# Row numbers first, a short warm-up, a new order at both ends, and transposed vectors held vector by vector

## The chip, the cores and the metric

The kernel runs on one core of a Trainium2 chip. The metric is the device time of one execution in microseconds (us); for a kernel it is the median of its runs. The kernel before takes 112.33 us (three runs: 112.3, 112.33 and 113.02).

## The reference

For each of 512 samples there are 27 vectors of 128 numbers (float32): one dense vector, and one row from each of 26 tables, picked by the sample's row number in that table (`ids`, 512 x 26). Ten tables are small (1,000 or 1,250 rows); the others have 1,250 to 125,000 rows. The reference computes

```
all_vecs = concat([dense, e_0 .. e_25])                 # 512 x 27 x 128
inter    = einsum('bnd,bmd->bnm', all_vecs, all_vecs)   # 512 x 27 x 27
z        = concat([dense, upper triangle of inter])     # 128 + 351 numbers
h        = concat([z, dense])                           # 607 numbers
h        = relu(h @ W_top1 + b_top1)                    # 512
h        = relu(h @ W_top2 + b_top2)                    # 256
y        = h @ W_top3                                   # 1
```

## The kernel before, in words

All five engines run streams written out by hand, and semaphores tie them together; within an engine the order is the order of the code. The 512 samples are four blocks t = 0 to 3 of 128 samples (T = 4). The transposed vectors are in `VT` (line 138): on the partitions the 128 components, behind them, for each of the 512 samples, its 27 vectors (NV = 27), so that the 27 values of a sample are neighbours.

**Front: the ten small tables (`HOT`).** They are not gathered but picked by products. For each of them ScalarE (ACT) casts the table to a rounded half, `high` (lines 450 to 453), and copies the row numbers into `ids_all` (`copy_ids`); VectorE (DVE) compares them with constants to make one-hots (line 536) and subtracts the rounded half to get `low` (line 541); TensorE (PE) multiplies both halves by the one-hots (`pick`, lines 282 and 287), and ACT copies the 128 x 512 result to its vector's place in `VT` (`copy_picked`, line 457). VectorE's one-hots of table h wait for the pick of table h-2. The row numbers of the first two tables come in a small transfer, `hot_ids`, and are spread over the partitions by a product (`spread_ids`, line 266); before and after it TensorE runs five warm-up products (`warm`, line 262). A float32 product shows as two records in the profile.

**Gathers.** The other 16 vectors of a block come by indirect DMAs that GpSimd (POOL) issues one by one (line 253), 16 a block, 64 in all, in four groups of four. They need the row numbers `idx`, which a DMA of ACT's queue fetches (line 491), the second on that queue. The gathers of t use the buffers of t-2 again. TensorE transposes a group (`turn(t, q)`, line 301), and ACT (groups 0 and 2) or VectorE (1 and 3) copies it to `VT` (`copy_turned`, `vt_copies`, line 212). For t = 0 this lies among the picks, for t + 1 among the work of block t.

**A block.** `gram(t, part)` (line 320) multiplies each sample's 27 vectors by themselves: 32 samples a part, four column tiles of TensorE side by side, four parts a block, into `gram_ps`. VectorE turns that (`square`, line 554) and packs the pairs (line 561); TensorE transposes the packed pairs in three pieces (`turn_pairs(t, r)`, line 350), ACT copies them, and `layer1_pairs(t, r)` (line 357) adds them to the first layer, whose dense part is `layer1_dense(t, half)` (line 335, two halves). Then come ReLUs on ACT (first half) and VectorE (second half), `layer2` (line 366, two halves), ReLUs and `layer3` (line 374). Layers 2 and 3 of block t-1 lie between the Gram parts of block t. Each result is sent out by SP, the queue that also fetches the tables.

Of the kernel before, what the change touches and what calls it, by code (L numbers as in the profile page):

```python
# [29 lines left out]
P = 128  # L30
Q = 32
# [5 lines left out]
DMA = 16  # L37


HOT = (1, 4, 5, 12, 14, 16, 25, 2, 3, 7)  # L40
GROUPS = (4, 4, 4, 4)
LOW_CHUNKS = 2
WARM = 5
SPREAD = 2
IDS = 4

# [15 lines left out]
def build(nc, idx_in, hot_ids_in, denseT_in, w_in_all, tables, H1, H2, out):  # L62
    D, B = denseT_in.shape
    NF = len(tables)
    NV = NF + 1
# [48 lines left out]
    with ExitStack() as ctx:  # L114
        def sb(name, shape, dt=F32):
            return ctx.enter_context(nc.sbuf_tensor(name, shape, dt))
# [18 lines left out]
        low = sb("low", [P, 2, KM * D], F32R)  # L135
        emb = sb("emb", [P, 2, NS, D])
        ident = sb("ident", [P, P])
        VT = sb("VT", [P, B, NV])
        denseT = sb("denseT", [P, B])
        Z = sb("Z", [P, NV - 1, Q])  # L140
        packed = sb("packed", [P, NR * P])
# [66 lines left out]
        def vt_copies(copy, t, q):  # L208

            for i, v, n in runs(groups[q]):  # L210
                src = turn_ps[:, q % 2, i:i + n, :].rearrange("d v b -> d b v")
                last = copy(VT[:, t * P:(t + 1) * P, v:v + n], src)  # L212
            return last

        block = ctx.enter_context(nc.Block())
# [1 line left out]
        @block.sync  # L217
        def _(sp):

            for h, f in enumerate(HOT):  # L220
                if h >= SPREAD + IDS:
                    sp.wait_ge(ids_copied, h - IDS + 1)
                if h >= SPREAD:
                    sp.dma_start(ids_wide[:, h % IDS, :], hot_ids_in[h:h + 1, :].to_broadcast([P, B])
                                 ).then_inc(ids_wide_in[h], DMA)
                if h >= TABS:
                    sp.wait_ge(low_ready, first_low[h - TABS + 1])
                sp.dma_start(hot_tab[:, h % TABS, 0:chunks[h] * D],
                             tables[f].rearrange("(p k) d -> p (k d)", k=chunks[h])).then_inc(hot_in[h], DMA)
                if h == 1:  # L230
                    sp.dma_start(denseT[:], denseT_in).then_inc(dense_in, DMA)
            for t in range(T):
                s = slice(t * P, (t + 1) * P)
                sp.wait_ge(y_ready, t + 1)
                sp.dma_start(out[s, :].rearrange("b o -> o b"), y[:, s]).then_inc(y_out, DMA)
            sp.wait_ge(y_out, DMA * T)
# [19 lines left out]

        @block.tensor
        def _(pe):
            def warm():

                for _ in range(WARM):
                    pe.matmul(h1_ps[:, 1, 0, :], ident[:], ident[:], start=True, stop=True)  # L262

            def spread_ids(h):
# [26 lines left out]
            def turn(t, q):  # L291

                i = t * NG + q
                if i >= 2:
                    if by_act(i - 2):
                        pe.wait_ge(vt_act, act_copies(i - 2))
                    else:
                        pe.wait_ge(vt_dve, dve_copies(i - 2))
                for k, v in enumerate(groups[q]):
                    pe.wait_ge(gathered[t % 2][slot[v]], DMA * (t // 2 + 1))  # L300
                    last = pe.transpose(turn_ps[:, q % 2, k, :], emb[:, t % 2, slot[v], :], ident[:])  # L301
                last.then_inc(turned, 1)

            def gram(t, part):

                if part == 0:
                    if t == 0:
                        pe.wait_ge(vt_hot, NH)
                        pe.wait_ge(dense_placed, 1)
                        pe.wait_ge(psum_zero, 1)  # L310
                    else:
                        pe.wait_ge(z_ready, NR * t)
                    pe.wait_ge(vt_act, act_copies(t * NG + NG - 1))
                    if t > 0:
                        pe.wait_ge(vt_dve, dve_copies(t * NG + NG - 1))
                for g in range(part * Q // GRAM_PARTS, (part + 1) * Q // GRAM_PARTS):
                    for j in range(NQ):
                        v = VT[:, t * P + j * Q + g, :]
                        c = (g % GB) * NV
                        last = pe.matmul(gram_ps[j * Q:j * Q + NV, g // GB, c:c + NV], v, v,  # L320
                                         start=True, stop=True, tile_position=(0, j * Q))
                if part == GRAM_PARTS - 1:
                    last.then_inc(gram_done, 1)

            def layer1_dense(t, half):

                if t == 0:
                    pe.wait_ge(w1_sum_ready, 1)
                    pe.wait_ge(vt_hot, NH)
                    pe.wait_ge(dense_in, DMA)  # L330
                else:
                    pe.wait_ge(h1_act, CH * t)
                    pe.wait_ge(h1_dve, CH * t)
                for o in range(half * CH, (half + 1) * CH):
                    pe.matmul(h1_ps[:, o // CH, o % CH, :], w1_sum[:, o * P:(o + 1) * P],  # L335
                              denseT[:, t * P:(t + 1) * P], start=(o % CH == 0), stop=False, skip_group_check=True)
# [39 lines left out]
                last.then_inc(y_done, 1)  # L376

            pe.wait_ge(ident_ready, 1)
            warm()
            pe.wait_ge(ident16_ready, 1)  # L380
            pe.wait_ge(hot_ids_cast, 1)
            for h in range(SPREAD):
                spread_ids(h)
            warm()
            for h in range(NH):
                pick(h)
                if 3 <= h < NG + 3:
                    turn(0, h - 3)
            for t in range(T):
                ahead = t < T - 1  # L390
                gram(t, 0)
                if t == 0:
                    turn(1, 0)
                else:
                    layer2(t - 1, 0)
                gram(t, 1)
                if t == 0:
                    turn(1, 1)
                else:
                    layer2(t - 1, 1)  # L400
                gram(t, 2)
                layer1_dense(t, 0)
                gram(t, 3)
                if t > 0:
                    layer3(t - 1)
                    if ahead:
                        turn(t + 1, 0)
                layer1_dense(t, 1)
                turn_pairs(t, 0)
                if t > 0 and ahead:  # L410
                    turn(t + 1, 1)
                turn_pairs(t, 1)
                layer1_pairs(t, 0)
                turn_pairs(t, 2)
                if ahead:
                    turn(t + 1, 2)
                layer1_pairs(t, 1)
                if ahead:
                    turn(t + 1, 3)
                layer1_pairs(t, 2)  # L420
            layer2(T - 1, 0)
            layer2(T - 1, 1)
            layer3(T - 1)
# [2 lines left out]
        def _(act):  # L426
# [12 lines left out]

            def place_dense():  # L440
                act.wait_ge(dense_in, DMA)
                act.copy(VT[:, :, 0], denseT[:]).then_inc(dense_placed, 1)

            def round_high(h):
                act.wait_ge(hot_in[h], DMA)
# [8 lines left out]

            def copy_picked(h):
                act.wait_ge(picked, h + 1)
                act.copy(VT[:, :, HOT[h] + 1], hot_ps[:, h % 2].rearrange("d t b -> d (t b)")).then_inc(vt_hot, 1)  # L457

            def copy_turned(t, q):

# [27 lines left out]
                act.copy(y[:, t * P:(t + 1) * P], y_ps).then_inc(y_ready, 1)  # L488

            act.dma_start(hot_ids[:], hot_ids_in[0:SPREAD, :]).then_inc(hot_ids_in_sem, DMA)  # L490
            act.dma_start(idx[:], idx_in.rearrange("p (t f) -> p t f", t=T)).then_inc(idx_in_sem, DMA)
            act.wait_ge(minus_row_ready, len(widths))

            act.activation(warm_up[:], minus_row[:, 0:1], ACT.Relu)
# [16 lines left out]
            for t in range(T):  # L511
                ahead = t < T - 1
                if t == 0:
                    copy_turned(1, 0)
                else:
                    relu2(t - 1)
                    copy_y(t - 1)
                    if ahead:
                        copy_turned(t + 1, 0)
                for r in range(NR):  # L520
                    copy_pairs(t, r)
                if ahead:
                    copy_turned(t + 1, 2)
                relu1(t)
            relu2(T - 1)
            copy_y(T - 1)

        @block.vector
        def _(dve):
# [47 lines left out]
                                  ).then_inc(h2_dve, 1)  # L577


            dve.wait_ge(ident_ready, 1)  # L580
            dve.tensor_copy(ident16[:], ident[:]).then_inc(ident16_ready, 1)
            dve.wait_ge(hot_ids_in_sem, DMA)
# [1 line left out]
            dve.memset(packed[:, NZ:], 0.0).then_inc(pad_zero, 1)  # L584
            for h in range(NH):
                split(h)
            dve.memset(gram_ps[:], 0.0).then_inc(psum_zero, 1)
            dve.wait_ge(w_in, DMA)
            dve.tensor_tensor(w1_sum[:], w1_dense[:, 0, :], w1_dense[:, 1, :], ALU.add).then_inc(w1_sum_ready, 1)
            for t in range(T):  # L590
                ahead = t < T - 1
                if t == 0:
                    copy_turned(1, 1)
                else:
                    relu2(t - 1)
                square(t)
                if ahead:
                    if t > 0:
                        copy_turned(t + 1, 1)
                    copy_turned(t + 1, 3)  # L600
                relu1(t)
            relu2(T - 1)


# [60 lines left out]
```

## Time and profile before

| what | before |
|---|---|
| median of three runs | 112.33 us |
| the profiled execution's own time | 113.06 us |
| its span, from the first to the last instruction | 111.3 us |
| PE busy / PEld busy (weight loads) | 100.7 us / 82.2 us |
| DVE busy / ACT busy / POOL busy | 65.1 us / 46.1 us / 67.0 us |
| mean granted clock of TensorE | 0.954 |

An engine's busy time is a sum over the whole span. TensorE's share of 91% says that it is occupied nearly always; it doesn't say that it is what the others wait for, since the records of products overlap each other and a slow feeder can spread them out. The rows below are from views that show order and waits.

### The profile page before, as it was taken

What the parts mean: (1) busy time and instruction counts of PE and PEld (TensorE: products, weight loads), DVE (VectorE), ACT (ScalarE), POOL (GpSimd) and SP (SyncE); (2) the same over time, 40 slices, a digit from 0 to 9 for tenths busy, and PEclk for the clock granted to TensorE, in tenths of its full rate; (3) what the DMA queues carried; (4) which work ended last, traced back from release to release, by engine and by line L of the source; (5) the groups of instructions that cost most, each with busy time, mean ns of one, the idle gap of its engine ahead of it and who ended that gap; (6) DMA issues with size and microseconds to landing.
All of it is one profiled execution on the core that took longest, in us unless ns stands there. A gap on an engine that the chain in (4) does not pass through costs nothing.

```text
span 111.3 us, 3535 instructions
## 1 busy us (share of the span) xinstructions
PE 100.7 (91%) x1502; PEld 82.2 (74%) x1502; DVE 65.1 (58%) x202; ACT 46.1 (41%) x82; POOL 67.0 (60%) x72
## 2 busy tenths in 40 slices
PE   4999999999999999995987999999995667999892
PEld 4697888787788676773866998798884536887880
DVE  1199999999999999995136311843156002214421
ACT  3449966669987825404302401532142201010222
POOL 3077777777777777778777677777777760000000
PEclk9999999999999999999999999999999755589999
DMA  3999999999993111110221112211222110000000
GB/s 112 362 228 395 364 384 409 323 389 354 303 294 138 47 50 50 47 53 24 57 66 47 53 53 66 58 53 47 62 62 56 47 47 24 6 0 6 6 0 0
DMA packets 5101, 14.30 MB, mean 129 GB/s; under 512 B 1495, under 2 KB 1499, under 8 KB 4957
## 3 DMA queue, kind: packets, MB, share of 16 engines
q1 hardware_dynamic: 2744, 8.00, 20.3%
q0 software_dynamic: 2048, 4.20, 13.4%
q10 hardware_dynamic: 292, 1.88, 4.4%
q8 instruction: 12, 0.20, 0.7%
q14 instruction: 5, 0.03, 0.1%
HBM read 14.07 MB, written 0.00 MB: 126 GB/s over the span
## 4 chain that ended last, share of the span: by engine, by line
PE 84%; POOL 6%; issue 3%; DMA 2%; ACT 2%; DVE 1%; POOLq 0%
PE h_ps L282 20%; PE h_ps L287 18%; PE gram_ps L320 11%; PE h_ps L357 9%; PE turn_ps L301 6%; POOL emb L253 5%; PE zt_ps L366 5%; PE h_ps L262 4%; PE h_own L366 4%; PE h_ps L335 3%; DMA emb<-in_tbl,idx 2%; PE zt_ps L374 2%; ACT VT L457 1%; DVE packed L561 1%; PE h_own L350 1%
## 5 line engine op out<-in xcount | busy, mean ns | idle before, releaser
L253 POOL DMA_INDIRECT emb<-in_tbl,idx x64 | 66.1, 1033 | 23.4 <-issue 17.7
L536 DVE TENSOR_SCALAR onehot<-ids_all 128x512 fp32r<-128x512 f16 x86 | 30.9, 429 | 2.4 <-ACT ids_all L437 2.4
L282 PE MATMUL h_ps<-onehot,high 128*128 128x512 f32 x86 | 24.0, 424 | 0.0
L287 PE MATMUL h_ps<-onehot,low 128*128 128x512 f32 x86 | 21.7, 396 | 0.0
L282 PEld LDWEIGHTS h_ps<-onehot,high 128*128 128x128 f32 x86 | 16.6, 198 | 5.2 <-DVE onehot L536 1.1
L287 PEld LDWEIGHTS h_ps<-onehot,low 128*128 128x128 f32 x86 | 15.6, 188 | 4.0
L457 ACT COPY VT<-h_ps 128x512 f32<-128x512 f32 x10 | 12.2, 1221 | 12.4 <-PE h_ps L287 12.4
L541 DVE TENSOR_TENSOR low<-hot_tab,high 128x256 fp32r<-128x256 f32 x43 | 15.2, 412 | 0.0
L301 PE MATMUL turn_ps<-ident,emb 128*128 128x128 f32 x64 | 11.8, 293 | 3.7 <-DMA emb<-in_tbl,idx 3.7
L320 PE MATMUL gram_ps<-VT 128*27 128x27 f32 x1024 | 13.0, 195 | 1.9 <-ACT VT L457 1.3
L357 PE MATMUL h_ps<-ZT,w_all 128*128 128x128 f32 x96 | 14.5, 302 | 0.0
L320 PEld LDWEIGHTS gram_ps<-VT 128*27 128x27 f32 x1024 | 11.0, 107 | 4.8 <-ACT VT L457 1.7
L212 DVE COPY VT<-turn_ps 128x128 f32<-128x128 f32 (+2 forms) x12 | 5.1, 498 | 15.5 <-PE turn_ps L301 15.5
L357 PEld LDWEIGHTS h_ps<-ZT,w_all 128*128 128x128 f32 x96 | 13.4, 217 | 0.5 <-ACT ZT L468 0.5
L301 PEld LDWEIGHTS turn_ps<-ident,emb 128*128 128x128 f32 x64 | 7.7, 144 | 6.5 <-DMA emb<-in_tbl,idx 5.1
L212 ACT COPY VT<-turn_ps 128x128 f32<-128x128 f32 (+2 forms) x20 | 8.7, 553 | 5.5 <-PE turn_ps L301 5.5
L453 ACT CAST high<-hot_tab 128x1024 fp32r<-128x1024 f32 (+1 forms) x9 | 10.4, 1157 | 0.0
L554 DVE STREAM_TRANSPOSE Z<-gram_ps 128x192 f32<-128x192 f32 (+1 forms) x12 | 5.6, 465 | 7.5 <-PE gram_ps L320 7.5
L576 DVE TENSOR_SCALAR h<-h_own,w_all 128x128 f32<-128x128 f32 x4 | 1.4, 351 | 11.5 <-PE h_own L366 11.5
L366 PE MATMUL zt_ps<-h,w_all 128*128 128x128 f32 x32 | 7.5, 317 | 0.0
L437 ACT ACTIVATE ids_all<-ids_wide,minus_row 128x512 f16<-128x512 uint32 x8 | 5.8, 728 | 3.5 <-DMA ids_wide<-in_hot_ids 3.5
L484 ACT ACTIVATE h<-zt_ps,w_all 128x128 f32<-128x128 f32 x4 | 1.5, 367 | 13.8 <-PE h_own L366 13.8
(42 smaller groups left out, 69.1 us busy)
## 6 DMA issues: line engine op xcount, KB each, us to landing
hot_tab<-in_tbl SPq DMA_DIRECT2D x7, 512.0 KB, 7.2
ids_wide<-in_hot_ids SPq DMA_DIRECT2D x8, 256.0 KB, 7.3
hot_tab<-in_tbl SPq DMA_DIRECT2D x3, 640.0 KB, 5.6
w_all<-in_w ACTq DMA_DIRECT2D x1, 1796.0 KB, 8.4
emb<-in_tbl,idx POOLq DMA_INDIRECT x64, 2.6
denseT<-in_denseT SPq DMA_DIRECT2D x1, 256.0 KB, 5.0
out_y<-y SPq DMA_DIRECT2D x4, 0.5 KB
idx<-in_idx ACTq DMA_DIRECT2D x1, 32.0 KB, 4.2
```

Source lines behind the costliest of these rows:

```text
L212: last = copy(VT[:, t * P:(t + 1) * P, v:v + n], src)
L253: pool.indirect_dma_start(emb[:, t % 2, slot[v], :], None, tables[v - 1], bass.IndirectOffsetOnAxis(idx[:, t, slot[v]:slot[v] + 1], 0)).th ...
L282: pe.matmul(acc, high[:, h % 2, k * D:(k + 1) * D], onehot[:, h % 2, k, :], start=(k == 0), stop=False)
L287: last = pe.matmul(acc, low[:, h % 2, k * D:(k + 1) * D], onehot[:, h % 2, k, :], start=False, stop=(k == n - 1))
L301: last = pe.transpose(turn_ps[:, q % 2, k, :], emb[:, t % 2, slot[v], :], ident[:])
L320: last = pe.matmul(gram_ps[j * Q:j * Q + NV, g // GB, c:c + NV], v, v, start=True, stop=True, tile_position=(0, j * Q))
L357: last = pe.matmul(h1_ps[:, o // CH, o % CH, :], w1_pair[:, r, o * P:(o + 1) * P], ZT[:, r, :], start=False, stop=(r == NR - 1), skip_grou ...
L366: last = pe.matmul(h2_ps[o], w2[:, k, o * P:(o + 1) * P], h1[:, k, :], start=(k == 0), stop=(k == C1 - 1))
L453: act.copy(high[:, h % 2, 0:w], hot_tab[:, h % TABS, 0:w]).then_inc(high_ready, 1)
L457: act.copy(VT[:, :, HOT[h] + 1], hot_ps[:, h % 2].rearrange("d t b -> d (t b)")).then_inc(vt_hot, 1)
L536: dve.tensor_scalar(onehot[:, h % 2, k, :], ids_all[:, h % IDS, :], float(k), None, ALU.is_equal).then_inc(onehot_ready, 1)
L541: dve.tensor_tensor(low[:, h % 2, w], hot_tab[:, h % TABS, w], high[:, h % 2, w].bitcast(F32), ALU.subtract).then_inc(low_ready, 1)
```

## The change

`VT` is turned round: for each vector its 512 samples are neighbours, and the 27 values of a sample lie 512 numbers (2 KB) apart. The copies into it write contiguous places; the Gram loads and products read with that step. The row numbers `idx` are fetched by the first DMA of SP's queue and not by the second of ACT's. The warm-up has three products before the spread and two after it, where it had five and five. The memset of the Gram banks is the first instruction of VectorE and not the last of the front. At t = 0, half of the dense layer and the first turn of t = 1 stand ahead of the first Gram part; the first half waits for nine of the ten picked vectors only; the third turn of t = 1 stands among the Gram parts, and ACT copies it before its copies of pairs. At the end, the two last turns of t = 3 stand behind the whole first layer of t = 2, with both halves of layer 2 of t = 2 between them, so that the Gram parts of t = 3 have only half of the dense layer among them; the copies and ReLUs on ACT and VectorE follow that order.

```diff
--- before.py
+++ after.py
@@ -40,7 +40,7 @@
 HOT = (1, 4, 5, 12, 14, 16, 25, 2, 3, 7)
 GROUPS = (4, 4, 4, 4)
 LOW_CHUNKS = 2
-WARM = 5
+WARM = (3, 2)
 SPREAD = 2
 IDS = 4
 
@@ -135,7 +135,7 @@
         low = sb("low", [P, 2, KM * D], F32R)
         emb = sb("emb", [P, 2, NS, D])
         ident = sb("ident", [P, P])
-        VT = sb("VT", [P, B, NV])
+        VT = sb("VT", [P, NV, B])
         denseT = sb("denseT", [P, B])
         Z = sb("Z", [P, NV - 1, Q])
         packed = sb("packed", [P, NR * P])
@@ -208,8 +208,7 @@
         def vt_copies(copy, t, q):
 
             for i, v, n in runs(groups[q]):
-                src = turn_ps[:, q % 2, i:i + n, :].rearrange("d v b -> d b v")
-                last = copy(VT[:, t * P:(t + 1) * P, v:v + n], src)
+                last = copy(VT[:, v:v + n, t * P:(t + 1) * P], turn_ps[:, q % 2, i:i + n, :])
             return last
 
         block = ctx.enter_context(nc.Block())
@@ -217,6 +216,7 @@
         @block.sync
         def _(sp):
 
+            sp.dma_start(idx[:], idx_in.rearrange("p (t f) -> p t f", t=T)).then_inc(idx_in_sem, DMA)
             for h, f in enumerate(HOT):
                 if h >= SPREAD + IDS:
                     sp.wait_ge(ids_copied, h - IDS + 1)
@@ -256,9 +256,9 @@
 
         @block.tensor
         def _(pe):
-            def warm():
-
-                for _ in range(WARM):
+            def warm(n):
+
+                for _ in range(n):
                     pe.matmul(h1_ps[:, 1, 0, :], ident[:], ident[:], start=True, stop=True)
 
             def spread_ids(h):
@@ -315,7 +315,7 @@
                         pe.wait_ge(vt_dve, dve_copies(t * NG + NG - 1))
                 for g in range(part * Q // GRAM_PARTS, (part + 1) * Q // GRAM_PARTS):
                     for j in range(NQ):
-                        v = VT[:, t * P + j * Q + g, :]
+                        v = VT[:, :, t * P + j * Q + g]
                         c = (g % GB) * NV
                         last = pe.matmul(gram_ps[j * Q:j * Q + NV, g // GB, c:c + NV], v, v,
                                          start=True, stop=True, tile_position=(0, j * Q))
@@ -326,7 +326,7 @@
 
                 if t == 0:
                     pe.wait_ge(w1_sum_ready, 1)
-                    pe.wait_ge(vt_hot, NH)
+                    pe.wait_ge(vt_hot, NH - 1 + half)
                     pe.wait_ge(dense_in, DMA)
                 else:
                     pe.wait_ge(h1_act, CH * t)
@@ -376,48 +376,63 @@
                 last.then_inc(y_done, 1)
 
             pe.wait_ge(ident_ready, 1)
-            warm()
+            warm(WARM[0])
             pe.wait_ge(ident16_ready, 1)
             pe.wait_ge(hot_ids_cast, 1)
             for h in range(SPREAD):
                 spread_ids(h)
-            warm()
+            warm(WARM[1])
             for h in range(NH):
                 pick(h)
                 if 3 <= h < NG + 3:
                     turn(0, h - 3)
+            layer1_dense(0, 0)
+            turn(1, 0)
+            gram(0, 0)
+            turn(1, 1)
+            gram(0, 1)
+            layer1_dense(0, 1)
+            gram(0, 2)
+            turn(1, 2)
+            gram(0, 3)
             for t in range(T):
                 ahead = t < T - 1
-                gram(t, 0)
-                if t == 0:
-                    turn(1, 0)
-                else:
+                if 0 < t < T - 1:
+                    gram(t, 0)
                     layer2(t - 1, 0)
-                gram(t, 1)
-                if t == 0:
-                    turn(1, 1)
-                else:
+                    gram(t, 1)
                     layer2(t - 1, 1)
-                gram(t, 2)
-                layer1_dense(t, 0)
-                gram(t, 3)
-                if t > 0:
+                    gram(t, 2)
+                    layer1_dense(t, 0)
+                    gram(t, 3)
                     layer3(t - 1)
-                    if ahead:
-                        turn(t + 1, 0)
-                layer1_dense(t, 1)
+                    turn(t + 1, 0)
+                    layer1_dense(t, 1)
+                elif t == T - 1:
+                    layer3(t - 1)
+                    layer1_dense(t, 0)
+                    gram(t, 0)
+                    gram(t, 1)
+                    layer1_dense(t, 1)
+                    gram(t, 2)
+                    gram(t, 3)
                 turn_pairs(t, 0)
-                if t > 0 and ahead:
+                if 0 < t and ahead:
                     turn(t + 1, 1)
                 turn_pairs(t, 1)
                 layer1_pairs(t, 0)
                 turn_pairs(t, 2)
-                if ahead:
+                if 0 < t < T - 2:
                     turn(t + 1, 2)
                 layer1_pairs(t, 1)
-                if ahead:
+                if t < T - 2:
                     turn(t + 1, 3)
                 layer1_pairs(t, 2)
+                if t == T - 2:
+                    turn(t + 1, 2)
+                    layer2(t, 0)
+                    layer2(t, 1)
+                    turn(t + 1, 3)
             layer2(T - 1, 0)
             layer2(T - 1, 1)
             layer3(T - 1)
@@ -439,7 +454,7 @@
 
             def place_dense():
                 act.wait_ge(dense_in, DMA)
-                act.copy(VT[:, :, 0], denseT[:]).then_inc(dense_placed, 1)
+                act.copy(VT[:, 0, :], denseT[:]).then_inc(dense_placed, 1)
 
             def round_high(h):
                 act.wait_ge(hot_in[h], DMA)
@@ -454,7 +469,7 @@
 
             def copy_picked(h):
                 act.wait_ge(picked, h + 1)
-                act.copy(VT[:, :, HOT[h] + 1], hot_ps[:, h % 2].rearrange("d t b -> d (t b)")).then_inc(vt_hot, 1)
+                act.copy(VT[:, HOT[h] + 1, :], hot_ps[:, h % 2].rearrange("d t b -> d (t b)")).then_inc(vt_hot, 1)
 
             def copy_turned(t, q):
 
@@ -488,7 +503,6 @@
                 act.copy(y[:, t * P:(t + 1) * P], y_ps).then_inc(y_ready, 1)
 
             act.dma_start(hot_ids[:], hot_ids_in[0:SPREAD, :]).then_inc(hot_ids_in_sem, DMA)
-            act.dma_start(idx[:], idx_in.rearrange("p (t f) -> p t f", t=T)).then_inc(idx_in_sem, DMA)
             act.wait_ge(minus_row_ready, len(widths))
 
             act.activation(warm_up[:], minus_row[:, 0:1], ACT.Relu)
@@ -512,16 +526,21 @@
                 ahead = t < T - 1
                 if t == 0:
                     copy_turned(1, 0)
-                else:
+                    copy_turned(1, 2)
+                elif ahead:
                     relu2(t - 1)
                     copy_y(t - 1)
-                    if ahead:
-                        copy_turned(t + 1, 0)
+                    copy_turned(t + 1, 0)
+                else:
+                    copy_y(t - 1)
                 for r in range(NR):
                     copy_pairs(t, r)
-                if ahead:
+                if 0 < t < T - 2:
                     copy_turned(t + 1, 2)
                 relu1(t)
+                if t == T - 2:
+                    copy_turned(t + 1, 2)
+                    relu2(t)
             relu2(T - 1)
             copy_y(T - 1)
 
@@ -577,6 +596,7 @@
                                   ).then_inc(h2_dve, 1)
 
 
+            dve.memset(gram_ps[:], 0.0).then_inc(psum_zero, 1)
             dve.wait_ge(ident_ready, 1)
             dve.tensor_copy(ident16[:], ident[:]).then_inc(ident16_ready, 1)
             dve.wait_ge(hot_ids_in_sem, DMA)
@@ -584,21 +604,23 @@
             dve.memset(packed[:, NZ:], 0.0).then_inc(pad_zero, 1)
             for h in range(NH):
                 split(h)
-            dve.memset(gram_ps[:], 0.0).then_inc(psum_zero, 1)
             dve.wait_ge(w_in, DMA)
             dve.tensor_tensor(w1_sum[:], w1_dense[:, 0, :], w1_dense[:, 1, :], ALU.add).then_inc(w1_sum_ready, 1)
             for t in range(T):
                 ahead = t < T - 1
                 if t == 0:
                     copy_turned(1, 1)
-                else:
+                elif ahead:
                     relu2(t - 1)
                 square(t)
-                if ahead:
-                    if t > 0:
-                        copy_turned(t + 1, 1)
+                if 0 < t and ahead:
+                    copy_turned(t + 1, 1)
+                if t < T - 2:
                     copy_turned(t + 1, 3)
                 relu1(t)
+                if t == T - 2:
+                    relu2(t)
+                    copy_turned(t + 1, 3)
             relu2(T - 1)
 
 
```

## Rows read from the trace of the kernel before

**Rows 1.** Chain of waits in order of time: start us, duration us, what.

```profile
51.22 1.18 ACT VT L457
52.44 0.78 PE gram_ps L320 x53
...
57.88 0.40 DVE Z L554
...
63.63 0.86 PE gram_ps L320 x50
...
65.57 0.67 PE gram_ps L320 x51
...
73.45 0.89 PE h_ps L357 x8
...
75.67 0.71 PE gram_ps L320 x48
...
90.20 2.44 DMA emb<-in_tbl,idx
92.69 0.47 PE turn_ps L301
...
100.93 0.64 PE gram_ps L320 x49
```

**Rows 2.** Windows: stretch, length, busy PE, PEld, DVE, ACT, POOL, granted clock, DMA, GB/s.

```profile
20.00:40.00 20.00, 20.00 (x94) 15.66 (x93) 20.00 (x59) 15.42 (x22) 15.74 (x15) 1.00 0.73 249
...
87.80:97.90 10.10, 8.40 (x109) 6.90 (x113) 1.30 (x3) 1.28 (x3) 2.73 (x3) 0.50 0.10 28
```

**Rows 3.** Groups by line and shape: busy us, mean ns, idle before.

```profile
L282 PEld LDWEIGHTS h_ps<-onehot,high 128*128 128x128 f32 x86 | 16.6, 198 | 5.2 <-DVE onehot L536 1.1
...
L457 ACT COPY VT<-h_ps 128x512 f32<-128x512 f32 x10 | 12.2, 1221 | 12.4 <-PE h_ps L287 12.4
...
L554 DVE STREAM_TRANSPOSE Z<-gram_ps 128x448 f32<-128x448 f32 x4 | 2.6, 639 | 0.0
...
L212 DVE COPY VT<-turn_ps 128x512 f32<-128x512 f32 x3 | 2.1, 692 | 12.0 <-PE turn_ps L301 12.0
...
L587 DVE MEMSET gram_ps<- 128x1024 f32 x1 | 0.9, 912 | 0.2 <-issue 0.2
...
L450 ACT CAST high<-hot_tab 128x512 fp32r<-128x512 f32 x1 | 0.6, 607 | 0.0
```

**Rows 4.** Order of time, first 6 us: start us, us, engine, line.

```profile
0.73 0.54 ACTq L490 DMA_DIRECT2D hot_ids<-in_hot_ids  x1
...
0.74 0.89 SPq L228 DMA_DIRECT2D hot_tab<-in_tbl  x2
...
1.31 0.36 ACTq L491 DMA_DIRECT2D idx<-in_idx  x1
...
1.52 2.50 PE L262 MATMUL h_ps<-ident 128*128 128x128 f32 x10 [1.52 <-POOL ident L243]
...
2.48 0.42 DVE L583 CAST hot_ids<-hot_ids 2x512 f16<-2x512 uint32 x1 [0.76 <-DMA hot_ids<-in_hot_ids]
...
3.96 0.60 PE L266 MATMUL h_own<-hot_ids,ident 2*128 2x512 f16 x1
...
5.31 2.96 DVE L536 TENSOR_SCALAR onehot<-ids_all 128x512 fp32r<-128x512 f16 x8 [2.41 <-ACT ids_all L437]
...
5.82 1.23 POOL L253 DMA_INDIRECT emb<-in_tbl,idx  x1 [4.18 <-DMA idx<-in_idx]
```

**Rows 5.** Order of time, the third turn of pairs of t=2.

```profile
84.71 0.27 PE L350 MATMUL zt_ps<-ident,packed 128*128 128x128 f32 x1
```

**Rows 6.** Order of time, POOL's 33rd and 34th gathers.

```profile
50.02 2.41 POOL L253 DMA_INDIRECT emb<-in_tbl,idx  x1 [0.30 <-issue]
...
52.73 0.94 POOL L253 DMA_INDIRECT emb<-in_tbl,idx  x1 [0.30 <-issue]
```

## The prediction

> **What bounds the kernel now.** I read the chain of waits in order of time first, because the kernel has three stretches with three limits, and an average over them hides all three.
>
> Up to 51.2 us the picks run [rows 1]. In the table of windows VectorE is busy for 20.00 of the 20 us from 20 to 40, and TensorE shows 20.00 too [rows 2]; but the loads of TensorE's picks wait for the one-hots VectorE builds, 1.1 us in all [rows 3], while VectorE has no idle time there. So that stage ends when VectorE's queue of one-hots ends, and moves only with its start, 5.31 us [rows 4].
>
> From 51.2 to about 84.7 TensorE itself is the bound. The sample block t=0 takes it from 52.44 to 63.63, t=1 from there to 75.67, and the third turn of pairs of t=2 stands at 84.71 with no long wait before it [rows 1, 5].
>
> From there to 92.69 the gathers set the time: TensorE transposes each gathered table as it lands, and the chain runs through the last gather (issued 90.20, landed 92.64) [rows 1]. POOL issues the second half at one gather every 1.25 us (52.73 to 90.20 is 30 steps) [rows 1, 6]. The time of the last is thus fixed by the first, which starts at 5.82, after POOL stood 4.18 us waiting for the row numbers [rows 4]. What must follow the last gather is long: 92.69 to 111.3 is 18.6 us, with a third of the pairs' layer, layer 2 of t=2 and the Gram products of t=3 in it. The granted clock is 0.50 (1.2 GHz) from 87.8 to 97.9, after TensorE had had little but single transposes to do [rows 2].
>
> **Row numbers first.** Their DMA now leads SP's queue (0.74) and is no longer second on ACT's (1.31) behind two 512 KB tables. Nearest row: hot_ids, first on its queue at 0.73, is used at 2.48, 1.75 us later; the upper bound is today's 4.5 us from issue to first gather [rows 4]. Row numbers have 32 KB against 4 KB, so I take 2.25: first gather near 3.0 in place of 5.82, a gain of 2.8 us (bounds 0.6 and 3.3). Every SP transfer is issued about 0.45 us later for it. For the first table that is covered, since VectorE needs it only after its first eight one-hots (2.96 us [rows 4]). POOL's pace stays. One gather, the 33rd, took 2.41 us where the next took 0.94 [rows 6]; it runs beside VectorE's memset, which is moved away, but is also the first to reuse a buffer. I leave these 1.4 us where they are and keep their loss as a lower bound. Last landing: 92.64 - 2.8 = 89.9.
>
> **Short warm-up.** Ten records in 2.50 us [rows 4] are five products; three take 1.5. The spread then starts at 1.52 + 1.5 = 3.02 and not 3.96; the cast it needs ends at 2.90, so 0.95 us is near all there is to gain (bounds 0 and 1.0). VectorE's one-hots, and the end of the picks, come 0.95 earlier: 50.25. Of the second warm-up 1.5 us go as well, ahead of picks that VectorE paces anyway: nothing. If the clock rises later for it, the picks lag at first; but in the code VectorE's one-hots wait only for the pick two tables back, so a lag of some 1 us is absorbed: 0 to 1 us, taken as 0.
>
> **Memset of the Gram banks to the front:** 0.91 us [rows 3] from a stretch where TensorE still had picks to do to one where VectorE waits for the identity. Nothing both times.
>
> **Front order.** Today TensorE idles from 51.2 to 52.44 for ACT's last copy (1.18) [rows 1]. Now half of the dense layer and turn(1,0) stand there: 2 x 4 records at 0.11 (eight take 0.89 [rows 1]) = 0.9. The copy, now to contiguous places, should take about 0.61, as ACT's cast of the same shape does [rows 3], and is hidden. Gram starts at 50.25 + 0.95 = 51.2. The block up to its end keeps its contents (four parts, two turns, one dense half: 5.4 us), so 56.6; afterwards one turn less remains (-0.45), while the gap until the packed pairs come is empty now and was filled with dense work before, at no difference. t=0 ends at 61.9, 1.7 earlier. t=1 is unchanged.
>
> **End order.** The third turn of pairs of t=2 comes at 84.71 - 1.7 = 83.0; two thirds of the pairs' layer (1.8) end at 84.9, no longer held between the transposes. turn(3,2) needs gathers up to the 60th, which lands 4 x 1.25 before the last, at 84.9; turn ends 85.4, layer 2 of t=2 (16 records, 1.8) at 87.2. Then TensorE waits for gathers again, until 89.9: **slack 2.7 us**. New queueing: VectorE's copy of turn(3,3) now stands behind its share of relu2(2), and ACT's copy of turn(3,2) behind relu1(2); both end before the last landing. After that: transpose 0.5, VectorE's copy 0.69 [rows 3] beside layer 3 and half of the dense layer (0.9): Gram at 91.2. Four parts at 0.67 [rows 1] and the other dense half 0.45: 94.3. Today that point is 101.57 and the rest to the end takes 9.7 us [rows 1]; its order is unchanged: 104.0. TensorE again has few transposes from 87.2 to 90, so the clock may fall to its lower level once more; part of Gram and pairs would then double for some us. I add 0.9 (bounds 0 and 2).
>
> **Vector by vector.** ACT's and VectorE's copies get contiguous places and become cheaper, but apart from the one above they are off the path. The price is on the other side: Gram's loads and products now read 27 values 2 KB apart, where they read 27 neighbours. No row shows TensorE doing that. The nearest read is VectorE's transpose, which reads the Gram banks at steps of 27 values at 639 ns for 448 elements, 1.43 ns each with its start in it: no penalty to be seen. The nearest strided access of SBUF is a write: ACT's copy into every 27th place takes 1221 ns for 512, against 607 contiguous: 1.2 ns more per element [rows 3]. Gram's 64 records in 0.67 us are 10.5 ns each for 27 values. So a part costs between 0.67 us (no penalty); 1.19 if the four column tiles pay 27 x 1.2 = 32 ns side by side (8 ns a record); and 2.75 if they pay one after another. There are 16 parts; the 12 of t=0 to 2 are hidden up to 2.7 / 12 = 0.22 us each. I take the lower end, since the nearest row that is a read shows none, and keep the others as rivals.
>
> A rule speaks against the change here: the Trainium skill, Advanced Engine Details and Errata, section SBUF Cachelines, says that SBUF is read in lines of 16 bytes and that an access which goes to another line each time pays a penalty. ACT's copy agrees with it (1221 against 607 ns); for TensorE no run here shows it yet. By it the sum would be that of one of the first two rivals below.
>
> **Sum.** 104.9 us of span against 111.3: -6.4, made of 2.8 for the gathers' start and some 4.5 for the work taken from behind the last one, less 0.9 for the clock; what the warm-up and the front order gain is slack ahead of the last gather. The execution took 113.06, so 106.7; the median of the runs is 112.33, 0.73 lower: **106.0**. Own range 103.2 (the 1.4 us gone, full clock, 0.5 more from the row numbers) to 109.
>
> **Rivals.**
> 1. *Slower: strided reads, tiles one after another.* Place: Gram's loads and products. At 2.75 us a part, TensorE reaches turn(3,3) at 87.2 + 12 x 2.08 = 112.2; 1.4 for turn, layer 3 and dense, 11.4 for Gram, 9.7 for the rest: span 134.7, time 135.8. It decides from about 1.25 us a part: there TensorE arrives at 94.2, and 1.4 + 5.4 + 9.7 give 110.7, today's span less 0.6; at 1.4 a part the span is 113. For: Gram already takes values faster than any other work (0.39 ns each), so it is nearest to a limit of the reads. Against: the transpose row.
> 2. *Strided reads, side by side*, 1.19 us a part: arrival 93.4, then 1.4 + 5.2 + 9.7: span 109.7, time 110.8. The gathers' gain is eaten, not all of it.
> 3. *The row numbers land no sooner* (128 small pieces among the tables): gain 0.6 and not 2.8; last landing 92.0; time 108.2. Against it stands hot_ids.
>
> **Numbers.** Forecast 0.53, rival 2 0.19, rival 3 0.05, between rivals 1 and 2 near today's time 0.07, rival 1 from 1.4 us upwards 0.16. The range 103.5 to 113.0 holds the forecast nearly whole, rivals 2 and 3 and the cases near today's, some 0.81. One per cent, 1.1 us, is about what a measurement of this kernel can tell from no change. Faster by more: 0.53 + 0.19 + 0.05 less a little of rival 2, 0.74; within: 0.08; slower: 0.18.
>
> **What would show it.** In the profile after: POOL's first gather near 3.0 us and the last landing near 90; VectorE's one-hots from 4.4; no idle TensorE at 50 to 51; turn(3,3) as the last wait for a gather, with layer 2 of t=2 ahead of it; Gram parts of 0.67 to 0.8 us. A Gram part over 1.25 us, with no wait for gathers left at t=3, would make the forecast wrong.

## The result: 5% slower, and a Gram part costs 1.7 us

The changed kernel takes 118.44 us (median of 10 runs) against 113.16 us for the kernel before beside it: ratio 1.052, 95% interval 1.047 to 1.057. The forecast was 106.0 us, range 103.5 to 113.0. The profiled execution took 118.35 us, its span is 116.5 us, and the mean granted clock is 1.0 where it was 0.954. Where single runs or their number are given below, they are those that the comparison uses; disturbed ones are left out, the furthest off being two of the experiment e3, at 126.7 us.

First the start, in order of time, in the changed kernel (answers to [rows 4]):

```profile
0.74 0.41 SPq L219 DMA_DIRECT2D idx<-in_idx  x1
...
2.80 1.10 POOL L253 DMA_INDIRECT emb<-in_tbl,idx  x1 [1.16 <-DMA idx<-in_idx]
...
3.10 0.60 PE L266 MATMUL h_own<-hot_ids,ident 2*128 2x512 f16 x1
...
4.46 2.99 DVE L555 TENSOR_SCALAR onehot<-ids_all 128x512 fp32r<-128x512 f16 x8 [1.85 <-ACT ids_all L452]
```

The first gather starts at 2.80 us (before 5.82) and the one-hots at 4.46 (before 5.31): both as forecast. Now the chain of waits (answers to [rows 1]):

```profile
50.32 0.45 PE h_ps L335 x4
50.77 0.44 PE turn_ps L301 x4
51.21 1.71 PE gram_ps L320 x45
...
68.11 1.70 PE gram_ps L320 x45
...
97.89 0.44 PE turn_ps L301 x4
98.35 0.60 PE zt_ps L374 x4
98.95 0.64 PE h_ps L335 x4
99.59 3.29 PE gram_ps L320 x96
102.88 0.64 PE h_ps L335 x4
103.52 3.31 PE gram_ps L320 x87
```

Gram starts at 51.21, the forecast's 51.2. But each part takes 1.7 us (the two double ones of t=3 take 3.3) where it took 0.67. turn(3,3) starts at 97.89, long after the last gather, which is issued at 88.97: no wait for a gather is left, and from 50 us on the chain runs through TensorE, but for VectorE's packing of pairs (near 60 and 107 us) and the last ReLU and copy. It is the sign of being wrong that the prediction had named: parts over 1.25 us and no wait for gathers at t=3. Last, the groups by line (answers to [rows 3]; busy us, mean ns):

```profile
L320 PE MATMUL gram_ps<-VT 128*27 128x27 f32 x1024 | 28.3, 290 | 0.0
...
L472 ACT COPY VT<-h_ps 128x512 f32<-128x512 f32 x10 | 5.8, 580 | 13.5 <-PE h_ps L287 13.5
...
L499 ACT ACTIVATE h<-zt_ps,w_all 128x128 f32<-128x128 f32 x4 | 3.8, 938 | 11.5 <-PE h_own L366 11.5
```

In the kernel before, Gram and the ReLU (there L484) read:

```profile
L320 PE MATMUL gram_ps<-VT 128*27 128x27 f32 x1024 | 13.0, 195 | 1.9 <-ACT VT L457 1.3 <-issue 0.5
...
L484 ACT ACTIVATE h<-zt_ps,w_all 128x128 f32<-128x128 f32 x4 | 1.5, 367 | 13.8 <-PE h_own L366 13.8
```

Gram's products are busy for 28.3 us, 13.0 before. ACT's copy of a picked vector fell from 1221 to 580 ns, as forecast. And ACT's ReLU behind layer 2, whose work is the same, took 367 ns before and takes 938 ns: the change slows another engine too.

### The profile page after: what moved, and what is told of

Its sections match the earlier page's. It is cut to its first block, busy times and chain, and to the rows that moved or that the text cites. A ratio compares the mean times of both kernels' runs of the same rounds, so it can differ in the third digit from the quotient of the medians.

```text
span 116.5 us, 3515 instructions
## 1 busy us (share of the span) xinstructions
PE 109.6 (94%) x1492; PEld 93.7 (80%) x1492; DVE 70.0 (60%) x202; ACT 45.9 (39%) x82; POOL 68.8 (59%) x72
## 4 chain that ended last, share of the span: by engine, by line
PE 91%; DMA 3%; DVE 2%; ACT 1%; issue 1%; SPq 0%
PE gram_ps L320 24%; PE h_ps L282 20%; PE h_ps L287 17%; PE h_ps L357 10%; PE turn_ps L301 7%; PE zt_ps L366 4%; PE h_ps L335 4%; DMA hot_tab<-in_tbl 3%; PE h_own L366 3%; PE zt_ps L374 2%; DVE packed L580 1%; DVE Z L573 1%; PE zt_ps L350 1%; PE h_own L350 1%; ACT high L465 1%
## 5 line engine op out<-in xcount | busy, mean ns | idle before, releaser
L253 POOL DMA_INDIRECT emb<-in_tbl,idx x64 | 67.9, 1061 | 20.4 <-issue 18.6
L320 PE MATMUL gram_ps<-VT 128*27 128x27 f32 x1024 | 28.3, 290 | 0.0
L320 PEld LDWEIGHTS gram_ps<-VT 128*27 128x27 f32 x1024 | 26.7, 217 | 1.9 <-issue 0.3
L357 PE MATMUL h_ps<-ZT,w_all 128*128 128x128 f32 x96 | 12.5, 278 | 0.0
L357 PEld LDWEIGHTS h_ps<-ZT,w_all 128*128 128x128 f32 x96 | 11.5, 192 | 0.2
L472 ACT COPY VT<-h_ps 128x512 f32<-128x512 f32 x10 | 5.8, 580 | 13.5 <-PE h_ps L287 13.5
L595 DVE TENSOR_SCALAR h<-h_own,w_all 128x128 f32<-128x128 f32 x4 | 3.7, 932 | 10.9 <-PE h_own L366 10.9
L301 PE MATMUL turn_ps<-ident,emb 128*128 128x128 f32 x64 | 9.8, 276 | 0.0
L499 ACT ACTIVATE h<-zt_ps,w_all 128x128 f32<-128x128 f32 x4 | 3.8, 938 | 11.5 <-PE h_own L366 11.5
L483 ACT COPY ZT<-zt_ps 128x128 f32<-128x128 f32 x8 | 2.2, 273 | 13.4 <-PE zt_ps L350 13.4
```

Source lines behind the costliest of these rows:

```text
L253: pool.indirect_dma_start(emb[:, t % 2, slot[v], :], None, tables[v - 1], bass.IndirectOffsetOnAxis(idx[:, t, slot[v]:slot[v] + 1], 0)).th ...
L357: last = pe.matmul(h1_ps[:, o // CH, o % CH, :], w1_pair[:, r, o * P:(o + 1) * P], ZT[:, r, :], start=False, stop=(r == NR - 1), skip_grou ...
```

## The experiments

**Layout undone, layout alone.** Two kernels tell the layout from everything else. e1 is the changed kernel with

```diff
-        VT = sb("VT", [P, NV, B])
+        VT = sb("VT", [P, B, NV])
```

and the copies and Gram reads to match; e2 is the kernel before with the opposite edit.

> The changed kernel with the transposed vectors held sample by sample again; all other parts of the change stay. Theory (TensorE's strided reads cost the time): a Gram part falls from 1.7 us to about 0.67, the wait for gathers ahead of t=3 comes back, last landing near 90 us, and the time is what the forecast gave for no penalty, 104 to 108 us. Rival (one of the new orders costs the time): Gram parts fall, but the time stays at 113 us or above.

> The kernel before with only the transposed vectors held vector by vector. Theory: Gram parts of 1.7 us, no wait for gathers left ahead of t=3 (the 12 parts ahead of it take 12 us more against 8 us of waiting before), 4 us more for the parts of t=3: 117 to 121 us. Rival (the orders cost the time): 111 to 114 us.

e1: 109.38 and 110.13 us, before beside it 111.03 to 112.61. e2: 119.03 us, ratio 1.062 (1.049 to 1.075), with Gram parts of 1.7 to 1.8 us. The groups of Gram's products, in e1 and then in e2:

```profile
L321 PE MATMUL gram_ps<-VT 128*27 128x27 f32 x1024 | 13.4, 192 | 4.8 <-issue 4.3
```

```profile
L319 PE MATMUL gram_ps<-VT 128*27 128x27 f32 x1024 | 28.8, 290 | 0.7 <-ACT VT L456 0.7
```

So the layout costs 6.7 us in the kernel before and some 8.5 in the changed kernel (e1 and the changed kernel were measured apart); the orders do not cause the loss. The theory holds, but e1 missed its range of 104 to 108, and the wait for gathers did not come back as foretold; that is taken up below.

**How the price comes about.** The changed kernel with extra Gram-like parts, each of 64 records, that read at other steps or with fewer column tiles. Here it is the one of step 4; `at` is where a sample's values begin:

```diff
+                        pe.matmul(gram_ps[o:o + NV, g // GB, c:c + NV], take(at, 4), take(at, 4), start=True, stop=True, tile_position=(0, o))
```

> The changed kernel with 13 extra Gram-like parts of 64 records each ahead of the Gram parts of t=3, one for each way of reading 27 values (step between values for load and product; tiles in use); their results are overwritten by the real Gram parts. Theory A (reads are fetched in lines and the four tiles share the fetches): step 1 about 0.6 us a part, step 2 at most 1.0, step 4 about 1.7 and from there flat (8, 64, 511, 512 alike); strided load with contiguous product and the reverse: about 1.7 each if load and product are fetched side by side, about 1.1 if they share; with one tile strided costs hardly more than contiguous (both near 1.7 or above). Theory B (a conflict of the 2 KB step): 512 costs 1.7 us, 511 and 64 cost 0.6 to 0.8. Theory C (each tile pays its own penalty for each value, side by side): one tile strided costs 3 to 4 times one tile contiguous, 5 us or more against 1.7.

The chain of waits through them; the granted clock is 1.00 all along. L336 is step 512 for load and product, L342 step 1, L354 step 4, L366 step 64, L378 load 512 with product 1; L390 is step 512 on two tiles, L402 on one, L408 step 1 on one. At steps 511 and 512 the samples that the tiles read at a time lie 32 values apart, as in the kernel; at steps 1 to 64 they lie 128 apart:

```profile
99.43 1.65 PE gram_ps L336 x47
...
101.16 0.55 PE gram_ps L342 x41
...
103.32 0.95 PE gram_ps L354 x60
...
107.00 2.29 PE gram_ps L366 x40
...
110.58 0.87 PE gram_ps L378 x54
...
113.98 1.89 PE gram_ps L390 x62
...
117.34 3.72 PE gram_ps L402 x64
121.06 1.73 PE gram_ps L408 x63
```

On one tile, 64 records take 3.72 us at step 512 and 1.73 at step 1: a strided value costs 2.15 times a neighbour. Two tiles take 1.89, half of 3.72: they pay side by side. Four tiles side by side would take 0.93, and at step 4 they do (0.95). But at step 512 they take 1.65 and at step 64 even 2.29, where the step alone would give 0.93. So two prices lie on top of each other: one for each strided value, paid by each tile for itself, and one that only appears with four tiles at some steps. It needs both reads: with the load alone at step 512 (L378) four tiles take 0.87 us, with the product alone 1.21, and not 1.65. Step 511 gave 1.19 us. (Those two parts, 1.19 and 1.21, are broken by a gap that no wait accounts for, and may read some 0.2 too long: two tiles at step 1, broken in the same way, took 1.09 us where half of 1.73 is 0.87.) None of the three theories was right alone: A foretold 1.7 us at step 4, B at most 0.8 us at steps 64 and 511, C 5 us on one tile.

**Is the second price a matter of places?** The same with other pitches and other distances between the samples that the four tiles read at a time:

> The changed kernel with 12 extra Gram-like parts of 64 records ahead of the Gram parts of t=3; the vectors are held at a pitch of 544 values and the parts read steps 512, 513, 514, 516, 520, 528 and 544 with the four tiles 32 values apart, then step 512 with the tiles 1, 4, 8, 16 and 64 values apart; their results are overwritten. Theory (beside a doubled price for each strided value, the four tiles' reads collide when their places differ by certain powers of two): parts at step 512 depend on the distance between tiles, from 0.95 to over 2 us, and odd pitches (513, 516, 520) take 0.95 to 1.2 at a distance of 32. Rival (the conflict is within one tile's own row of reads, at a step of 512): all five distances take 1.65 us at step 512, and 513 to 528 less.

L337 is step 512 with the tiles 32 values apart, as in the kernel; L342 is 513 and L352 516 at that distance; L382 is step 512 with the tiles 8 apart:

```profile
100.01 1.72 PE gram_ps L337 x46
101.73 0.83 PE gram_ps L342 x40
...
104.08 0.80 PE gram_ps L352 x51
...
115.27 0.87 PE gram_ps L382 x53
```

With a few records of each that stand among their neighbours, 513, 516 and distance 8 take 0.9 to 0.95 us, the price of the step alone (distance 8 although the granted clock was 0.71 there). Distance 16 took 1.14 at full clock, with a gap in it. So step 512 is not dear by itself, as the rival has it: at the same step the price depends on the distance between the tiles, and the reads of the four tiles get in each other's way. Nor does every padding help: step 544 at distance 32 took 1.76 us at full clock (with a gap), where 514, 520 and 528 took 1.06 to 1.1. Distances 1 and 64 at step 512 took 1.75 and 2.80 us, but in part at the lower clock (0.67 and 0.58 granted), so they are no measure here. Which places collide, by what rule, stays open.

**The same in the kernel.** Four values of padding a vector:

```diff
-        VT = sb("VT", [P, NV, B])
+        VT = sb("VT", [P, NV, B + 4])
```

> The changed kernel with the vectors held at a pitch of 516 values in place of 512; nothing else differs. Theory (a part of the loss is a conflict of reads 2 KB apart): Gram parts of 0.95 to 1.2 us in place of 1.68, TensorE at turn(3,3) near 91 us, time 107 to 111 us. Rival (only the step beyond a line counts, as the notes' rule alone would have it): no change, 118 us.

109.14, 109.41 and 110.17 us (ratio to before 0.972, 0.966 to 0.979): 9 us less than the changed kernel's 118.44, and the same as e1. Its groups by line:

```profile
L320 PE MATMUL gram_ps<-VT 128*27 128x27 f32 x1024 | 18.1, 227 | 2.5 <-issue 2.4
...
L499 ACT ACTIVATE h<-zt_ps,w_all 128x128 f32<-128x128 f32 x4 | 1.5, 368 | 12.6 <-PE h_own L366 12.6
```

Gram is busy for 18.1 us and not 28.3, a part takes 1.0 us, and the ReLU is back at 368 ns. The theory holds, and the rival, which had no change, is out.

**The neighbours.** In p2 ACT copies 128x128 values while TensorE reads at step 512, then at step 1, then rests:

```diff
+                for k in range(4):
+                    act.copy(emb[:, 0, k, :], turn_ps[:, 0, 0, :])
```

> The changed kernel with, ahead of the Gram parts of t=3, ten extra strided parts (step 512), then sixteen extra contiguous parts (step 1), then TensorE at rest; during each of the three ACT makes four copies of 128x128 from PSUM to SBUF, four from SBUF to PSUM and four within SBUF. The results of the extra parts are overwritten. Theory A (strided reads take up SBUF's accesses for others too): copies that write to SBUF take about 1.2 to 1.5 us beside strided parts and about 0.3 us beside contiguous parts and at rest. Theory B (engines do not disturb each other at SBUF; the long ACT operations in the changed kernel have another cause): 0.27 to 0.35 us in all three.

By line: L483, L485 and L487 beside step 512, L504, L506 and L508 with TensorE at rest, each time PSUM to SBUF, SBUF to PSUM, SBUF to SBUF (busy us, mean ns):

```profile
L483 ACT COPY emb<-turn_ps 128x128 f32<-128x128 f32 x4 | 4.0, 1404 | 0.7 <-PE gram_ps L336 0.7
L485 ACT COPY turn_ps<-emb 128x128 f32<-128x128 f32 x4 | 3.6, 952 | 0.0
...
L487 ACT COPY emb<-emb 128x128 f32<-128x128 f32 x4 | 1.9, 676 | 0.0
...
L508 ACT COPY emb<-emb 128x128 f32<-128x128 f32 x4 | 0.9, 322 | 0.0
...
L506 ACT COPY turn_ps<-emb 128x128 f32<-128x128 f32 x4 | 0.9, 304 | 0.0
...
L504 ACT COPY emb<-turn_ps 128x128 f32<-128x128 f32 x4 | 0.8, 279 | 26.1 <-PE gram_ps L336 26.1
```

Writes to SBUF take five times as long (1404 against 279 ns), reads three times (952 against 304): so far theory A holds. Of the copies beside step 1 only the four within SBUF met TensorE's records; they took 323 ns, as at rest (322). The other eight fell into a gap of TensorE's stream, so for them p2 shows nothing.

**The rest of the change, with the layout undone.** e1 is the base; e3 puts the row numbers back to ACT's queue, e5 takes the long warm-up (`WARM = (5, 5)`), e4 the old order of blocks t=1 to 3, as here on TensorE:

```diff
-                if t == T - 2:
-                    turn(t + 1, 2)
-                    layer2(t, 0)
-                    layer2(t, 1)
-                    turn(t + 1, 3)
```

> The first experiment's kernel with the row numbers' DMA second on ACT's queue again. Theory (with cheap Gram parts the last gather sets the end): the first gather starts near 5.8 us and not 2.8, the last lands some 3 us later, and the time is 2.5 to 3 us above the first experiment's. Rival (TensorE's own work sets the end there): within 0.5 us of it.

> The first experiment's kernel with the long warm-up of before (five and five products). Theory (the picks' earlier end is slack ahead of the last gather): the picks end about 1 us later and the time is within 0.5 us of the first experiment's. Rival (the front still lies on the path): about 1 us more.

> The first experiment's kernel with the old order of blocks t=1 to 3 on TensorE, ACT and VectorE; the front order, the row numbers and the warm-up stay as changed. Theory: the last gather lands at the same time, and what stands behind it is 4 to 4.5 us longer: 3 to 5 us above the first experiment's time. Rival (the new end order brings nothing): within 0.5 us of it.

e3: 109.05 and 110.13 us, the same as e1: by the time the rival holds, and the row numbers bring nothing there. In part that is luck: in e3's chain TensorE does wait for the last gather (issued at 88.87), Gram of t=3 starts 0.4 us later than in e1, and then the hole among its parts is shorter (1.04 us against 1.72). e5: 107.70 and 108.39 us, ratio to before 0.959 (0.954 to 0.964), on another chip than e1: the long warm-up costs nothing, but the time lies some 1.7 us under e1's and not within 0.5, so the expectation missed; which of chip and holes (2.5 us before Gram's products in e5's profile, 4.3 in e1's) makes that difference stays open. e4: 106.91, 107.73 and 108.08: 2 us *less* than e1, against theory and rival. The new end order is no gain. e1's chain shows where its time goes:

```profile
88.50 0.44 PE turn_ps L302 x4
...
90.72 0.44 PE turn_ps L302 x4
...
92.42 1.20 PE gram_ps L321 x83
...
94.56 1.72 issue
96.28 1.09 PE gram_ps L321 x71
...
99.42 1.71 PE h_ps L358 x8
```

turn(3,3) starts at 90.72 with no wait; the last gather was issued at 85.71. The forecast had TensorE there at 87.2. Then a hole of 1.72 us stands among the Gram parts, and eight pair records take 1.71 us where they take 0.89, at the lower clock (0.50 granted from 98.5 to 101.8). The table of waits of e1 sums the holes that nothing in the profile accounts for (us in all, how many, the longest):

```profile
PE gram_ps L321 <- issue: 4.3, 4, 1.7
```

4.3 us before Gram products, 0.5 before, none in the changed kernel. Each of the four holes begins 1 to 2.4 us behind a transfer of 16 KB on the instruction queue (the one at 94.56 behind a transfer at 93.48). p2 shows the same on a long stretch; first two bursts of records at step 512, then two at step 1:

```profile
106.94 3.35 PE L336 MATMUL gram_ps<-VT 128*27 128x27 f32 x128 [0.27 <-issue]
...
110.67 3.31 PE L336 MATMUL gram_ps<-VT 128*27 128x27 f32 x128 [0.38 <-issue]
...
118.40 1.27 PE L336 MATMUL gram_ps<-VT 128*27 128x27 f32 x128 [1.27 <-issue]
...
122.13 1.56 PE L336 MATMUL gram_ps<-VT 128*27 128x27 f32 x128 [2.46 <-issue]
```

The bursts of 128 records start 3.73 us apart at either step (3.45 to 4.0 in the whole stretch), with a transfer of 16 KB about as often (7 in the 28 us from 117 on): the cheaper records only wait longer. So a stream of short records seems to run ahead of its instructions; the cause was not tested by itself.

**Once more the old end**, with more runs: e7 is e4 again, e8 has it with the vectors at a pitch of 516, e10 with the row numbers late.

> The kernel of e4_old_end once more, with five rounds, as the base for the two beside it and as the version that may beat both kernels: 107 to 108.5 us, 4 to 5% under the kernel before.

> The changed kernel with the old order of blocks t=1 to 3 and the vectors at a pitch of 516 values. Theory (with the collisions gone a Gram part costs 1.0 us against 0.67, but its slower pace leaves no gaps in TensorE's instruction stream): Gram parts 0.95 to 1.05, idle time put down to issue under 1.5 us, 107 to 109 us, within 1 us of the old end with neighbouring values. Rival (reads at steps still cost as much as they look): 16 parts x 0.33 = 5 us more than that.

> The kernel of e4_old_end with the row numbers' DMA second on ACT's queue again. Theory (with the old end order the last gather stands ahead of a long tail, so its landing sets the end): 2 to 3 us more than e7_old_end_again, with waits for gathers at turn(3,2) and turn(3,3). Rival (TensorE's own work is the bound there too): within 0.5 us.

e7: ratio to before 0.962 (0.953 to 0.972), its runs 106.76 to 108.08: the fastest of all, and clear of both kernels (its median, 106.98, is just under the 107 foretold). e8: 0.977 (0.970 to 0.984), 108.96 us. e10: 0.983 (0.977 to 0.989), 109.64 us. By the medians of the runs compared the row numbers are worth 2.7 us once the last gather sets the end again, as the theory had it, which the chains of e7 and then e10 show at the last gather:

```profile
85.74 2.58 DMA emb<-in_tbl,idx
```

```profile
88.65 2.52 DMA emb<-in_tbl,idx
```

They are 2.9 us apart. e8's waits of Gram on issue did not vanish (1.6 us, as in e7; just above the 1.5 foretold), so that half of its theory fell; its Gram parts are 1.0 us, as foretold, and by the medians it is 2.0 us slower than e7: more than the 1 us of the theory, less than the rival's 5.

## Why the prediction was wrong, point by point

- **Row numbers, warm-up, memset, front order: right.** First gather 2.80 (forecast 3.0), one-hots 4.46 (4.4), Gram's start 51.21 (51.2). Only the memset was priced wrong: it was worth more than its forecast of nothing. The 33rd gather took 2.41 us beside it [rows 6], and 2.79 in e2, which keeps it there; in e10 the 33rd starts at the same moment, 49.91, with the memset at the front:

```profile
50.08 2.79 POOL L252 DMA_INDIRECT emb<-in_tbl,idx  x1 [0.31 <-issue]
...
50.18 0.91 DVE L586 MEMSET gram_ps<- 128x1024 f32 x1 [0.21 <-issue]
```

```profile
49.91 0.97 POOL L253 DMA_INDIRECT emb<-in_tbl,idx  x1 [0.30 <-issue]
```

The first use of a buffer again, the other explanation, is thus out. VectorE's sum of weights, which follows the memset, is out as well: in e3 a gather beside it (48.83 us) took 1.03 us. And e10's last gather is issued at 88.65 and not 90.20 although its first is as late as before's.

- **Vector by vector: the step that failed.** "I take the lower end, since the nearest row that is a read shows none": 0.67 us a part, measured 1.7. The row chosen, VectorE's transpose, reads PSUM; the row set aside, ACT's write, was the only one of SBUF, and its factor of 2.0 (1221 to 607 ns) is close to the 2.15 that one tile pays. The bounds 1.19 and 2.75 did hold the value. Neither rival had the mechanism whole: tiles pay side by side, as in rival 2, to about 0.95 us; the collision at 2 KB steps and 128 bytes between tiles adds 0.7, and no rival had it. The Trainium skill's rule (Advanced Engine Details and Errata, SBUF Cachelines) is that an access to another line each time pays, and the traces agree for the first price: step 4, a new line of 16 bytes each time, costs 0.95 us, and steps 513 and 516 cost 0.9 to 0.95.

- **The working around that term nearly held, in part by luck.** With 1.7 us in it, the prediction's sum reads 87.2 + 12 x 1.03 = 99.6 at turn(3,3), plus 1.4, plus 4 x 1.7 + 0.45, plus 9.7: a span of 118.0; measured 116.5, with turn(3,3) at 97.9. The holes that the sum leaves out (next point) do not come while Gram is slow. Its turning point, 1.25 us a part, lies between e6 (1.0 us a part, faster) and the changed kernel (1.7, slower).

- **The end order: wrong, too, and hidden by the first error.** With cheap Gram parts the forecast gave 106.0 us; e1 took 109.4 to 110.1. The forecast let four Gram parts and half of the dense layer run in 3.1 us; they took 4.95, 1.72 of it the hole. And it had TensorE at turn(3,3) at 87.2 where e1 has 90.72: holes at 57, 78 and 82 us, 2.6 us together, and copies that TensorE waits for before it can go on with the pairs of t=2. So the last gather, early at last, no longer mattered there. And the pair products that follow Gram ran at the lower clock, as above.

## What to carry to other kernels

Price a layout by its readers as well as its writers: ACT's copies won 0.6 us each and TensorE lost 1 us in each of 16 parts. Take the price of an access from a row of the same memory; a row of another memory is no nearer because it is also a read. Where several column tiles read at a large step, try a padded pitch, and measure which one, before the layout is given up: four values gave back 9 us here, while step 544 was as dear as 512. Neighbouring values stayed at least as good in this kernel: e1 equals e6, and e7 is 2.0 us faster than e8.

## What the runs showed of the hardware that was not expected

Strided reads that collide slow the other engines: ACT's copy into SBUF took 1404 ns in place of 279, and in the changed kernel gathers took up to 1.59 us, where 0.94 is usual. The Trainium skill (SBUF — State Buffer, SBUF: two separate sides) says that TensorE's and ACT's ports never wait on anyone; these runs show that ACT's copies do wait beside such reads, and the measurement decides. The effect goes with the collision: at a pitch of 516 the ReLU takes 368 ns and no gather after 51 us more than 0.96. And the granted clock was 1.00 to the end in the changed kernel, whose TensorE never paused for gathers, where it had been 0.50 (1.2 GHz) from 87.8 to 97.9 us [rows 2]. Eight pair records took 1.71 us in that stretch and take 0.89 in the changed kernel, so a small part of the loss came back.
